# Four chained convolution layers, one image after another: a new order of ScalarE's and VectorE's work at the seam of two images

## Chip, cores and metric

One core of a Trainium2 chip runs the whole program. The metric is the device time of one execution in microseconds. Profile times are counted from the span's start.

## What is computed

The input x is 16 images of 32 channels of 256 x 256, in float32. Four layers follow each other, each with a residual:

```python
x = x + L0_conv(_gn(x), ...)   # spectral: 16 x 16 low modes
x = x + L1_conv(_gn(x), ...)   # spectral: 32 x 32 low modes
x = x + L2_conv(_gn(x), W, b)  # 3 x 3 convolution, zero padding
x = x + L3_conv(_gn(x), weight)  # 5 x 5 convolution, reflected padding (written with fft2)
```

`_gn` is a group normalisation with groups of 2 channels: subtract the group's mean over its 2 x 256 x 256 values and divide by sqrt(variance + 1e-5).

## The kernel before

A first part (to about 880 us) handles the spectra of the two spectral layers for all images. The part that matters here, `spatial`, goes over the 16 images in turn. Five engines run their own programs, ordered by semaphores. In the code the layers' convolutions are called 3 (the 3 x 3 one, `conv3`) and 5 (the 5 x 5 one, `conv5`), and the normalised input of the 5 x 5 one is `n3`.

**TensorE.** Per image b it issues the 3 x 3 convolution of image b (33 steps, `three`), then the last two of 16 steps of the 5 x 5 convolution of image b-1 (`late`, steps 14 and 15), then the first 14 steps of image b (`main`). Two row groups of the array, r = 0 and r = 1, work side by side; r = 1 runs 24 slots behind r = 0. A slot is one matmul for each half of the columns. One planner writes the order of the single queue with a clock of its own: 215 ns for a slot, 108 ns for a synthesis or DFT part (`TIME5`, `TIME_WAVE`). The 5 x 5 steps go in pairs, each pair as SHARED, SHARED, EVEN, EVEN, ODD, ODD units. On r = 0 the two SHARED units of the first pair of main begin at slots 0 and 6, the EVEN units at slots 18 and 27. The inverse-DFT synthesis of the next image's input is mixed in, from slot 4 on; its part before slot 6 is three instructions on r = 0. The queue of TensorE is strict: a wait holds all that is behind it, on both row groups. In queue order stand: the end of both late SHARED units, the matmul of the moments (L1368), the matmul of the constant (L1375), the end of the late EVEN unit of step 14, main slot 0, slot 4, the end of the late EVEN unit of step 15, slot 6, and much later the late ODD units.

What the slots of main wait for: slot 0 for the deferred shared part of step 14 (bank 0 free), for three high sums and for `w5_high`; slot 2 for `w5_ready`; slot 4 for `const4_ready` (the synthesis uses bank 6, as the constant did) and for three low sums; slot 6 for the deferred shared part of step 15 (bank 1 free) and five high sums; slot 14 for five low sums; the EVEN units for the even parts of steps 14 and 15 and for three or five pieces of n3.

**ScalarE.** In `take_x3` it evicts the 33 steps of the 3 x 3 convolution (L1588, L1589) and, every fourth step, the high half of a wave part (`wave_part`, L1563). Then in `conv5`: the square root of the variance (L1626), three high sums (`sums3`, L1599), the high half of the 5 x 5 weights (L1632), five pieces of n3 (`normalise3`, L1609) with sum 3 before piece 4 and sum 4 after it, and then a list sorted by due times (`due`), which begins with the deferred evictions `take_shared(b-1, 14)` and `take_shared(b-1, 15)` (L1621).

**VectorE.** It takes the statistics of the 3 x 3 result (L1718) with the low half of the wave parts (L1688), makes mean and 1/std (L1758 to L1770), the 5 x 5 weights (L1784 to L1791), the low half of each sum (L1775) and of each piece (L1799), the constant `const4` (L1819), and the even and odd output parts (`take_x4`, L1807). Each piece n+1 on ScalarE waits for the low half of piece n, since n3 is written over x3 in place. Each low half waits for its high half.

**GpSimd.** `add_phases(n)` (L1521) makes sum n from x3 with two buffers, so add n waits for the low half of sum n-2.

The sums' ring has 12 places and one repeated row. Where a sum begins at place 0 it is written in two instructions: with image numbers 1, 4, 7, ... this is sum 2, with 2, 5, 8, ... sum 4, and with 0, 3, 6, ... neither of the first five.

Of the kernel before, what the change touches and what calls it, by code (L numbers as in the profile page):

```python
# [969 lines left out]
def spatial(nc, B, x, waves, turns, spectrum, y, bank, std2, rstd2, bias2, group_sum, centre_sb, w3, w5, w3_t, w5_centre,  # L970
# [11 lines left out]
    with own:  # L982
# [89 lines left out]
        S1 = 2 * MAIN + 1 + (BLOCKS - 4 * MAIN) // 2 + 1  # L1072
        S2 = STEPS + 1
        UNITS = 3 * STEPS5
        BANKS3 = [7, 0, 1, 2, 3, 4, 5] * 4 + [7, 2, 3, 4, 5]
        FREE3 = 2
        PRODUCTS = ((0, 0), (1, 0), (0, 1))
# [479 lines left out]
        @block.scalar  # L1557
        def _(act):
            def wave_part(b, t, banks=1):
                act.wait_ge(wave_summed, b * WAVES + t + 2)  # L1560
                for e in range(2):
                    src = wave_bank(t, banks)[HALF * e:HALF * (e + 1), :].rearrange("p (n y l) -> p n y l", n=2, l=RUN)
                    last = nc.scalar.activation(wave_v[0:HALF, t, e], src, ACT.Copy)  # L1563
                last.then_inc(wave_high, 1)

            def normalise2(b, s):


                act.wait_ge(x2_ready, b * STEPS + s + 3)
                nc.scalar.activation(n2[:, 2 * s + 1:2 * s + 3, 0, 1:W + 1], x2[(b * STEPS + s) % RING][:], ACT.Copy,  # L1570
                                     scale=rstd2_b[:]).then_inc(n2_high, 1)

            def take_x3(b, with_prev, with_next):

                act.wait_ge(image_ready, b * 3 + 2)
                if with_prev:
                    act.wait_ge(n3_low, b * S1 + 1)
                    act.wait_ge(sum_ready, b * S2)
                if with_next:
                    wave_part(b + 1, 0)  # L1580
                for s in range(STEPS3):
                    if s == STEPS3 - 1:
                        nc.scalar.activation(warm[:], eps[:], ACT.Sqrt)
                    rows, of = (2, P) if s < STEPS3 - 1 else (1, C)
                    src = bank[BANKS3[s]][0:of, 0:rows * W].rearrange("p (i k f) -> p i f k", i=rows, f=2)
                    act.wait_ge(conv3_done, b * STEPS3 + s + 1)
                    at = slice(2 * s + SHIFT, 2 * s + rows + SHIFT)
                    nc.scalar.activation(x3[0:of, at, 0:K], src[:, :, 0], ACT.Identity, bias=bias2_b[0:of])  # L1588
                    nc.scalar.activation(x3[0:of, at, PHASE + 1:PHASE + 1 + K], src[:, :, 1], ACT.Identity,  # L1589
                                         bias=bias2_b[0:of]).then_inc(x3_ready, 1)  # L1590
                    if with_next and s % 4 == 3 and s // 4 + 1 < WAVES:
                        wave_part(b + 1, s // 4 + 1)

            def sums3(b, n):
                act.wait_ge(sum_ready, b * S2 + n + 1)
                if read_s(b, n):
                    act.wait_ge(conv5_done, read_s(b, n))
                for to, rows in places_s(b, n):
                    last = nc.scalar.activation(s3[:, to:to + rows, 0, 0:K + 1], sums[n % SUMS][:, 0:rows, 0:K + 1],  # L1599
                                                ACT.Copy, scale=rstd3[:])  # L1600
                last.then_inc(s3_high, 1)

            def normalise3(b, n):

                tail, to, at, rows = place3(n)
                act.wait_ge(n3_low, b * S1 + n + 1)
                if tail and b:
                    act.wait_ge(conv5_done, b * UNITS)
                nc.scalar.activation((n3_tail if tail else n3)[:, to:to + rows, 0, :], x3[:, at + SHIFT:at + SHIFT + rows, :],  # L1609
                                     ACT.Copy, scale=rstd3[:]).then_inc(n3_high, 1)  # L1610

            def take_shared(b, s, old):
                if old and s == MAIN:
                    act.wait_ge(tail_ready, b * 2 + 2)
                if not old and s == 0:
                    act.wait_ge(const4_ready, b + 1)
                const = const4_tail if old else const4
                act.wait_ge(conv5_done, b * UNITS + (unit_at(s, SHARED) + 1))
                if b or s >= 2:
                    act.wait_ge(x4_ready, b * STEPS5 + (s - 1))  # L1620
                nc.scalar.activation(shared[s % 2][:].rearrange("p i k -> p (i k)"), bank[s % 2][:], ACT.Identity,  # L1621
                                     bias=const[:]).then_inc(shared_ready, 1)

            def conv5(b, with_prev, with_next):
                act.wait_ge(var3_ready, b + 1)
                nc.scalar.activation(std3[:], var3[:], ACT.Sqrt, bias=eps[:]).then_inc(std3_ready, 1)  # L1626

                act.wait_ge(rstd3_ready, b + 1)
                for n in range(3):
                    sums3(b, n)  # L1630
                act.wait_ge(centre5_ready, b + 1)
                nc.scalar.activation(changed(0), centre5.rearrange("p t (a m) -> p t a m", a=2), ACT.Copy).then_inc(w5_high, 1)  # L1632
                act.wait_ge(reflected, b + 1)
                for n in range(AHEAD):
                    if n > 3:
                        sums3(b, n - 1)
                    normalise3(b, n)
                sums3(b, AHEAD - 1)
                for _, kind, n, old in due(with_prev, with_next)[0]:
                    if kind == "shared":  # L1640
                        take_shared(b - 1 if old else b, n, old)
                    if kind == "sums":
                        sums3(b, n)
                    if kind == "layer3":
                        normalise3(b, n)
                    if kind == "layer2":
                        normalise2(b + 1, n)

            act.sem_inc(x3_ready, FREE3)
            for t in range(WAVES):  # L1650
                wave_part(0, t, 2)
            for s in range(STEPS):
                normalise2(0, s)

            for k, images in enumerate(splits(B)):
                act.wait_ge(written[k], 16 * SPEC_STORES * len(images))
            for b in range(B):
                take_x3(b, b > 0, b + 1 < B)
                conv5(b, b > 0, b + 1 < B)
            for s in range(MAIN, STEPS5):  # L1660
                take_shared(B - 1, s, True)

        @block.vector
        def _(dve):
            STAT_LINKS = 7

            def image_rstd(b):
                nc.vector.tensor_copy(rstd2_b[:], rstd2[:, bass.ds(b, 1)]).then_inc(image_ready, 1)
                dve.wait_ge(image_ready, b * 3 + 1)
# [41 lines left out]
            def statistics(b, with_next):  # L1711
# [14 lines left out]
                for g in range(EARLY):  # L1726
                    last = take(g, lambda f: records_early[:, 2 * g + f, :])
                    if g == 0:
                        for f, of in enumerate((EVENS, ODDS)):
                            for part in (slice(C, 2 * C), slice(HALF, P)):  # L1730
                                last = nc.vector.bn_stats(records_late[part, late(2 * PER3 + f)], x3[part, SHIFT, of])
                    if with_next and g % 4 == 3 and g // 4 + 1 < WAVES:
                        wave_part(b + 1, g // 4 + 1)
                last.then_inc(stat_step, 1)
                dve.wait_ge(stat_step, b * STAT_LINKS + 1)
# [5 lines left out]
                for u in range(PER3):  # L1741
                    g = EARLY + u
                    take(g, lambda f: records_late[:, late(2 * u + f)])
                    if with_next and g % 4 == 3 and g // 4 + 1 < WAVES:
                        wave_part(b + 1, g // 4 + 1)
                dve.wait_ge(x3_ready, b * STEPS3 + (STEPS3 + FREE3))
                for f, of in enumerate((EVENS, ODDS)):
# [31 lines left out]
            def weights5(b):  # L1779

                if b:
# [5 lines left out]
                                               less_std3[:], w5_centre[:, 1:3], ALU.mult,  # L1787
                                               ALU.add).then_inc(centre5_ready, 1)
                sums3(b, 0)
                dve.wait_ge(w5_high, b + 1)  # L1790
                nc.vector.tensor_tensor(changed(1), centre5.rearrange("p t (a m) -> p t a m", a=2), changed(0),  # L1791
                                        ALU.subtract).then_inc(w5_ready, 1)
# [17 lines left out]
            def conv5(b, with_prev, with_next):  # L1810
                weights5(b)
                for n in range(1, 3):
                    sums3(b, n)
                for n in range(AHEAD - 1):
                    normalise3(b, n)
                    if n == 2:
                        sums3(b, 3)
                dve.wait_ge(const_summed, b + 1)
                nc.vector.tensor_scalar(const4[:], bank[6][:, 0:1], -1.0, None, ALU.mult).then_inc(const4_ready, 1)  # L1819
                normalise3(b, AHEAD - 1)  # L1820
                sums3(b, AHEAD - 1)
                if with_next:
                    image_rstd(b + 1)
                for _, kind, n, old in due(with_prev, with_next)[1]:
                    if kind in ("even", "odd"):
                        take_x4(b - 1 if old else b, n, EVEN if kind == "even" else ODD)
                    if kind == "sums":
                        sums3(b, n)
# [71 lines left out]
```

## Time and profile before

| | before |
|---|---|
| median of 3 runs | 4398.36 us (4396.42 to 4405.07) |
| profiled execution, its own time | 4398.18 us |
| its span | 4396.4 us |
| mean granted TensorE clock | 0.935 |
| TensorE, VectorE, ScalarE, GpSimd busy | 91%, 68%, 51%, 18% |

A row of a timeline gives the start, the length, the engine, the line, what is written from what with its shape, how many instructions are merged, and in brackets the idle time before with its releaser. L numbers are lines of the kernel. The granted clock is 1.00 at 2.4 GHz and 0.50 at 1.2 GHz. One image takes about 222 us, and there are 15 seams at which an image has a predecessor.

### The profile page before, as it was taken

How to read it: one execution, taken by the hardware profiler on the slowest of the kernel's cores; microseconds unless marked ns; L12 is line 12 of the kernel's file. 1: busy time of each engine (PE TensorE's matmuls, PEld its weight loads, DVE VectorE, ACT ScalarE, POOL GpSimd, SP SyncE). 2: the span in 40 equal slices, each digit the busy share in tenths (PEclk: the TensorE clock that was granted, in tenths of full speed). 3: DMA queues.
4: the chain of work that ended last, by engine and by line, in shares of the span. 5: the costliest groups of instructions: out<-in, count | busy, mean ns of one | idle time of the engine just before them, and what ended most of it. 6: DMA issues, size and time to landing. Idle time of an engine off the chain costs nothing.

```text
span 4396.4 us, 171388 instructions
## 1 busy us (share of the span) xinstructions
PE 4015.4 (91%) x74524; PEld 3311.6 (75%) x74524; DVE 2989.9 (68%) x5002; ACT 2259.9 (51%) x3954; POOL 791.7 (18%) x1107
## 2 busy tenths in 40 slices
PE   6999784589999999999999999999999999999999
PEld 6999663368686878686868686868686969696857
DVE  7999796467676767676767676757575757575744
ACT  7888584244444444454444444444444444454433
POOL 4444301011111111111111111111111111111111
PEclk8999855689999999999999999999999999999999
DMA  8888512423232324242424141414141414150402
GB/s 280 283 279 283 155 48 59 115 53 100 63 100 60 103 57 106 54 109 50 113 49 115 46 117 46 117 45 118 42 121 38 125 34 129 31 132 24 125 24 69
DMA packets 524340, 441.37 MB, mean 100 GB/s; under 512 B 119009, under 2 KB 521441, under 8 KB 523617
## 3 DMA queue, kind: packets, MB, share of 16 engines
q1 hardware_dynamic: 523680, 431.54, 35.8%
q8 instruction: 541, 8.86, 0.8%
q14 instruction: 119, 0.97, 0.1%
HBM read 288.72 MB, written 142.61 MB: 98 GB/s over the span
## 4 chain that ended last, share of the span: by engine, by line
PE 76%; DVE 3%; ACT 1%; issue 1%; SPq 1%; DMA 1%; POOL 0%; ACTq 0%; POOLq 0%; DVEq 0%
PE bank L1356 49%; PE bank L1308 23%; PE bank L1259 3%; PE bank L1248 1%; DVE x L1799 1%; SPq L1169 1%; DVE s L1775 1%; ACT x L1609 1%; DMA x<-x_in 0%; ACT s L1599 0%; SPq L120 0%; POOL sums L1521 0%; DVE w L1791 0%; DVE n L1703 0%; ACT shared L1621 0%
## 5 line engine op out<-in xcount | busy, mean ns | idle before, releaser
L1356 PE MATMUL bank<-x,w 64*64 64x512 f16 x24192 | 2025.7, 377 | 0.0
L1356 PEld LDWEIGHTS bank<-x,w 64*64 64x64 f16 x24192 | 1222.2, 105 | 154.9 <-issue 0.9
L1356 PE MATMUL bank<-s,w 64*64 64x512 f16 x8832 | 1177.0, 385 | 147.8 <-ACT shared L1621 136.0
L1308 PE MATMUL bank<-n,w 64*64 64x512 f16 x18576 | 1191.6, 376 | 3.6 <-DVE x L1697 3.6
L1259 PE MATMUL bank<-waves_sb,wave 64*64 64x256 f16 x7680 | 1094.5, 270 | 6.2 <-DVE const L1819 6.2
L1308 PEld LDWEIGHTS bank<-n,w 64*64 64x64 f16 x18576 | 769.4, 106 | 249.4 <-issue 9.9
L1259 PEld LDWEIGHTS bank<-waves_sb,wave 64*64 64x64 f16 x7680 | 795.1, 191 | 48.3 <-issue 10.3
L1521 POOL TENSOR_TENSOR sums<-x 128x258 f32<-128x258 f32 x528 | 426.4, 810 | 1808.7 <-DVE s L1775 1808.7
L1356 PEld LDWEIGHTS bank<-s,w 64*64 64x64 f16 x8832 | 544.9, 107 | 224.6 <-issue 171.4
L1570 ACT ACTIVATE n<-x,rstd_b 128x512 f16<-128x512 f32 x512 | 368.5, 720 | 574.2 <-DVE x L1697 573.7
L1718 DVE BATCH_NORM_STATS2 shared<-x 128x6 f32<-128x256 f32 (+1 forms) x832 | 309.4, 414 | 385.0 <-ACT x L1589 381.8
L1588 ACT ACTIVATE x<-bank,bias_b 128x256 f32<-128x256 f32 x528 | 248.3, 470 | 572.9 <-PE bank L1308 568.4
L1807 DVE TENSOR_TENSOR x<-bank,shared 128x512 f32<-128x512 f32 x512 | 358.3, 700 | 251.1 <-PE bank L1356 247.1
L1609 ACT ACTIVATE x<-x,rstd 128x520 f16<-128x520 f32 (+1 forms) x464 | 332.7, 717 | 353.1 <-DVE x L1799 352.8
L1697 DVE TENSOR_TENSOR x<-bank,x 128x512 f32<-128x512 f32 x512 | 351.8, 687 | 203.1 <-PE bank L1259 147.8
L1703 DVE SCALAR_TENSOR_TENSOR n<-x,rstd_b,n 128x512 f16<-128x512 f32 x512 | 412.1, 805 | 111.7 <-ACT n L1570 105.3
L269 PE MATMUL bank<-t_parts,x_parts 128*128 128x64 f16 x6144 | 365.7, 237 | 30.6 <-DVE x_parts L383 18.1
L1799 DVE SCALAR_TENSOR_TENSOR x<-x,rstd 128x520 f16<-128x520 f32 (+1 forms) x464 | 367.5, 792 | 37.8 <-ACT x L1609 37.3
L269 PEld LDWEIGHTS bank<-t_parts,x_parts 128*128 128x128 f16 x6144 | 362.5, 115 | 31.8 <-issue 31.1
L1356 PE MATMUL bank<-n_tail,w 64*64 64x512 f16 x2688 | 340.2, 394 | 0.0
L1775 DVE SCALAR_TENSOR_TENSOR s<-sums,rstd,s 128x258 f16<-128x258 f32 (+1 forms) x613 | 286.9, 486 | 59.7 <-ACT s L1599 59.7
L1599 ACT ACTIVATE s<-sums,rstd 128x258 f16<-128x258 f32 (+1 forms) x613 | 287.3, 485 | 28.7 <-POOL sums L1521 18.6
(184 smaller groups left out, 4158.1 us busy)
## 6 DMA issues: line engine op xcount, KB each, us to landing
x_chunk<-x_in SPq DMA_DIRECT2D x128, 1024.0 KB, 7.6
x<-x_in SPq DMA_DIRECT2D x2048, 64.0 KB, 2.0
y_out<-x SPq DMA_DIRECT2D x1024, 128.0 KB, 2.4
spec_parts<-spectrum_dram SPq DMA_DIRECT2D x64, 128.0 KB
coeff<-coeff_r_in SPq DMA_DIRECT2D x8, 512.0 KB, 3.8
coeff<-coeff_i_in SPq DMA_DIRECT2D x8, 512.0 KB, 4.9
spectrum_dram<-spec SPq DMA_DIRECT2D x16, 256.0 KB, 2.9
spectrum_dram<-diagonal SPq DMA_DIRECT2D x16, 256.0 KB, 3.1
```

Of the source, the lines that this page charges most:

```text
L269: last = nc.tensor.matmul(out, parts[k][:, xp, yh, c, P * xh:P * (xh + 1)], t_parts[:, tp, yh, :].rearrange("p (r g q) -> p q r g", r=2, q ...
L1259: last = nc.tensor.matmul(bank[6 + s % 2][halves(j), W * n:W * (n + 1)], lhs, waves_sb[halves(r), part, :], start=(r == 0 and n == 0 and p ...
L1308: done = nc.tensor.matmul(bank[BANKS3[s]][halves(j), 0:rows * W], w3[halves(r), wh, a, d, :], n2[halves(r), at:at + rows, xh, d:d + W], st ...
L1356: done = nc.tensor.matmul(bank[on][halves(j), :], w[halves(r), wh, a, t, :], src[halves(r), at:at + 4, xh, k:k + K], start=(r == 0 and fir ...
L1521: nc.gpsimd.tensor_tensor(sums[n % SUMS][:, 0:rows, 0:K + 1], v[:, :, 0:K + 1], v[:, :, PHASE + 1:2 * PHASE], ALU.add).then_inc(sum_ready, 1)
L1570: nc.scalar.activation(n2[:, 2 * s + 1:2 * s + 3, 0, 1:W + 1], x2[(b * STEPS + s) % RING][:], ACT.Copy, scale=rstd2_b[:]).then_inc(n2_high, 1)
L1609: nc.scalar.activation((n3_tail if tail else n3)[:, to:to + rows, 0, :], x3[:, at + SHIFT:at + SHIFT + rows, :], ACT.Copy, scale=rstd3[:]) ...
L1697: nc.vector.tensor_tensor(place, bank[(6 if b else 4) + s % 2][:], place, ALU.add).then_inc(x2_ready, 1)
L1703: nc.vector.scalar_tensor_tensor(high_low[:, :, 1, 1:W + 1], x2[(b * STEPS + s) % RING][:], rstd2_b[:], high_low[:, :, 0, 1:W + 1], ALU.mu ...
L1775: last = nc.vector.scalar_tensor_tensor(s3[:, to:to + rows, 1, 0:K + 1], sums[n % SUMS][:, 0:rows, 0:K + 1], rstd3[:], s3[:, to:to + rows, ...
L1799: nc.vector.scalar_tensor_tensor(dst[:, :, 1, :], x3[:, at + SHIFT:at + SHIFT + rows, :], rstd3[:], dst[:, :, 0, :], ALU.mult, ALU.subtrac ...
L1807: nc.vector.tensor_tensor(x4[s % 2][:, :, q - EVEN:W:2], bank[2 * q + s % 2][:].rearrange("p (i k) -> p i k", k=K), shared[s % 2][:], ALU. ...
```

## The change

Three edits. In `conv5` of ScalarE the two deferred evictions of the image before stand first, ahead of the square root; they wait for the second link of the statistics, since their buffer holds the early records. Behind 1/std ScalarE makes sums 0 and 1, then piece 0, the high half of the weights, sum 2, then pieces 1 to 4. In `conv5` of VectorE piece 0 comes before the low half of the weights, `const4` right after piece 1, the even part of the deferred step 14 before piece 2, sum 3 after piece 3, and the even part of step 15 before piece 4. In the 3 x 3 stage both engines take each wave part one step earlier (s % 4 == 2 for 3).

```diff
--- before.py
+++ after.py
@@ -1072,6 +1072,7 @@
         S1 = 2 * MAIN + 1 + (BLOCKS - 4 * MAIN) // 2 + 1
         S2 = STEPS + 1
         UNITS = 3 * STEPS5
+        STAT_LINKS = 7
         BANKS3 = [7, 0, 1, 2, 3, 4, 5] * 4 + [7, 2, 3, 4, 5]
         FREE3 = 2
         PRODUCTS = ((0, 0), (1, 0), (0, 1))
@@ -1588,7 +1589,7 @@
                     nc.scalar.activation(x3[0:of, at, 0:K], src[:, :, 0], ACT.Identity, bias=bias2_b[0:of])
                     nc.scalar.activation(x3[0:of, at, PHASE + 1:PHASE + 1 + K], src[:, :, 1], ACT.Identity,
                                          bias=bias2_b[0:of]).then_inc(x3_ready, 1)
-                    if with_next and s % 4 == 3 and s // 4 + 1 < WAVES:
+                    if with_next and s % 4 == 2 and s // 4 + 1 < WAVES:
                         wave_part(b + 1, s // 4 + 1)
 
             def sums3(b, n):
@@ -1622,23 +1623,29 @@
                                      bias=const[:]).then_inc(shared_ready, 1)
 
             def conv5(b, with_prev, with_next):
+                if with_prev:
+                    act.wait_ge(stat_step, b * STAT_LINKS + 2)
+                    for s in range(MAIN, STEPS5):
+                        take_shared(b - 1, s, True)
                 act.wait_ge(var3_ready, b + 1)
                 nc.scalar.activation(std3[:], var3[:], ACT.Sqrt, bias=eps[:]).then_inc(std3_ready, 1)
 
                 act.wait_ge(rstd3_ready, b + 1)
-                for n in range(3):
-                    sums3(b, n)
+                act.wait_ge(reflected, b + 1)
+                sums3(b, 0)
+                sums3(b, 1)
+                normalise3(b, 0)
                 act.wait_ge(centre5_ready, b + 1)
                 nc.scalar.activation(changed(0), centre5.rearrange("p t (a m) -> p t a m", a=2), ACT.Copy).then_inc(w5_high, 1)
-                act.wait_ge(reflected, b + 1)
-                for n in range(AHEAD):
+                sums3(b, 2)
+                for n in range(1, AHEAD):
                     if n > 3:
                         sums3(b, n - 1)
                     normalise3(b, n)
                 sums3(b, AHEAD - 1)
                 for _, kind, n, old in due(with_prev, with_next)[0]:
-                    if kind == "shared":
-                        take_shared(b - 1 if old else b, n, old)
+                    if kind == "shared" and not old:
+                        take_shared(b, n, False)
                     if kind == "sums":
                         sums3(b, n)
                     if kind == "layer3":
@@ -1662,8 +1669,6 @@
 
         @block.vector
         def _(dve):
-            STAT_LINKS = 7
-
             def image_rstd(b):
                 nc.vector.tensor_copy(rstd2_b[:], rstd2[:, bass.ds(b, 1)]).then_inc(image_ready, 1)
                 dve.wait_ge(image_ready, b * 3 + 1)
@@ -1729,7 +1734,7 @@
                         for f, of in enumerate((EVENS, ODDS)):
                             for part in (slice(C, 2 * C), slice(HALF, P)):
                                 last = nc.vector.bn_stats(records_late[part, late(2 * PER3 + f)], x3[part, SHIFT, of])
-                    if with_next and g % 4 == 3 and g // 4 + 1 < WAVES:
+                    if with_next and g % 4 == 2 and g // 4 + 1 < WAVES:
                         wave_part(b + 1, g // 4 + 1)
                 last.then_inc(stat_step, 1)
                 dve.wait_ge(stat_step, b * STAT_LINKS + 1)
@@ -1741,7 +1746,7 @@
                 for u in range(PER3):
                     g = EARLY + u
                     take(g, lambda f: records_late[:, late(2 * u + f)])
-                    if with_next and g % 4 == 3 and g // 4 + 1 < WAVES:
+                    if with_next and g % 4 == 2 and g // 4 + 1 < WAVES:
                         wave_part(b + 1, g // 4 + 1)
                 dve.wait_ge(x3_ready, b * STEPS3 + (STEPS3 + FREE3))
                 for f, of in enumerate((EVENS, ODDS)):
@@ -1787,6 +1792,7 @@
                                                less_std3[:], w5_centre[:, 1:3], ALU.mult,
                                                ALU.add).then_inc(centre5_ready, 1)
                 sums3(b, 0)
+                normalise3(b, 0)
                 dve.wait_ge(w5_high, b + 1)
                 nc.vector.tensor_tensor(changed(1), centre5.rearrange("p t (a m) -> p t a m", a=2), changed(0),
                                         ALU.subtract).then_inc(w5_ready, 1)
@@ -1811,18 +1817,22 @@
                 weights5(b)
                 for n in range(1, 3):
                     sums3(b, n)
-                for n in range(AHEAD - 1):
-                    normalise3(b, n)
-                    if n == 2:
-                        sums3(b, 3)
+                normalise3(b, 1)
                 dve.wait_ge(const_summed, b + 1)
                 nc.vector.tensor_scalar(const4[:], bank[6][:, 0:1], -1.0, None, ALU.mult).then_inc(const4_ready, 1)
+                if with_prev:
+                    take_x4(b - 1, MAIN, EVEN)
+                normalise3(b, 2)
+                normalise3(b, 3)
+                sums3(b, 3)
+                if with_prev:
+                    take_x4(b - 1, MAIN + 1, EVEN)
                 normalise3(b, AHEAD - 1)
                 sums3(b, AHEAD - 1)
                 if with_next:
                     image_rstd(b + 1)
                 for _, kind, n, old in due(with_prev, with_next)[1]:
-                    if kind in ("even", "odd"):
+                    if kind == "odd" or kind == "even" and not old:
                         take_x4(b - 1 if old else b, n, EVEN if kind == "even" else ODD)
                     if kind == "sums":
                         sums3(b, n)
```

## Rows read from the trace of the kernel before

**Rows 1.** The page, busy time, share of the span and instructions of each engine.
```profile
PE 4015.4 (91%) x74524; PEld 3311.6 (75%) x74524; DVE 2989.9 (68%) x5002; ACT 2259.9 (51%) x3954; POOL 791.7 (18%) x1107
```

**Rows 2.** Waits of TensorE from the second image: us in total, times, longest.
```profile
PE bank L1356 <- ACT shared L1621: 136.0, 14, 10.0
PE bank L1356 <- issue: 9.4, 1, 9.4
```

**Rows 3.** Timeline of ScalarE, one seam: start, duration, instruction, idle before and its releaser.
```profile
2250.79 0.29 ACT L1626 ACTIVATE std<-var,eps 128x1 f32<-128x1 f32 x1 [4.63 <-DVE var L1765]
2251.57 0.92 ACT L1599 ACTIVATE s<-sums,rstd 128x258 f16<-128x258 f32 x2 [0.48 <-DVE shift L1770]
2253.55 0.51 ACT L1599 ACTIVATE s<-sums,rstd 128x258 f16<-128x258 f32 x1 [1.07 <-POOL sums L1521]
2253.97 0.51 ACT L1632 ACTIVATE w<-x 128x384 f16<-128x384 f32 x1
2254.38 0.71 ACT L1609 ACTIVATE x<-x,rstd 128x520 f16<-128x520 f32 x1
...
2263.14 0.50 ACT L1599 ACTIVATE s<-sums,rstd 128x258 f16<-128x258 f32 x1
2263.54 1.24 ACT L1621 ACTIVATE shared<-bank,const_tail 128x512 f32<-128x512 f32 x2
```

**Rows 4.** Timeline of VectorE, the same seam.
```profile
2252.12 0.49 DVE L1775 SCALAR_TENSOR_TENSOR s<-sums,rstd,s 128x258 f16<-128x258 f32 x1
2254.51 0.56 DVE L1791 TENSOR_TENSOR w<-x,w 128x384 f16<-128x384 f32 x1 [1.90 <-ACT w L1632]
2254.98 0.88 DVE L1775 SCALAR_TENSOR_TENSOR s<-sums,rstd,s 128x258 f16<-128x258 f32 x2
2255.78 1.22 DVE L1799 SCALAR_TENSOR_TENSOR x<-x,rstd 128x520 f16<-128x520 f32 x1
2257.80 0.76 DVE L1799 SCALAR_TENSOR_TENSOR x<-x,rstd 128x520 f16<-128x520 f32 x1 [0.80 <-ACT x L1609]
...
2261.31 0.49 DVE L1775 SCALAR_TENSOR_TENSOR s<-sums,rstd,s 128x258 f16<-128x258 f32 x1 [1.20 <-ACT s L1599]
...
2264.52 0.69 DVE L1807 TENSOR_TENSOR x<-bank,shared 128x512 f32<-128x512 f32 x1
```

**Rows 5.** Timeline of GpSimd, the same seam.
```profile
2252.79 0.73 POOL L1521 TENSOR_TENSOR sums<-x 128x258 f32<-128x258 f32 x1 [5.69 <-DVE s L1775]
2255.64 1.94 POOL L1521 TENSOR_TENSOR sums<-x 128x258 f32<-128x258 f32 x2 [2.13 <-DVE s L1775]
```

**Rows 6.** Timelines: first image (ScalarE, then TensorE), then the same seam (TensorE).
```profile
922.53 0.92 ACT L1599 ACTIVATE s<-sums,rstd 128x258 f16<-128x258 f32 x2 [0.48 <-DVE shift L1770]
...
933.65 0.49 PE L1259 MATMUL bank<-waves_sb,wave 64*64 64x256 f16 x2 [6.15 <-DVE const L1819]
...
2248.45 0.38 PE L1356 MATMUL bank<-s,w 64*64 64x512 f16 x2
...
2264.30 0.64 PE L1356 MATMUL bank<-s,w 64*64 64x512 f16 x2 [9.41 <-ACT shared L1621]
```

**Rows 7.** Windows: stretch, its us, busy time by engine, PEclk, DMA share, GB/s.
```profile
940.00:942.00 2.00, 2.00 (x22) 1.32 (x20) 0.00 (x0) 0.00 (x0) 0.00 (x0) 0.50 0.00 0
...
2256.00:2258.00 2.00, 0.00 (x0) 0.00 (x0) 1.20 (x2) 0.73 (x1) 1.59 (x2) 0.93 0.00 0
...
2267.00:2268.00 1.00, 1.00 (x18) 0.82 (x14) 0.69 (x1) 0.00 (x0) 0.00 (x0) 0.52 0.00 0
...
4255.30:4261.00 5.70, 5.64 (x56) 2.85 (x60) 1.47 (x3) 0.94 (x2) 0.73 (x1) 0.50 0.01 3
```

**Rows 8.** Timelines of TensorE and ScalarE in the 3x3 stage before that seam.
```profile
2190.91 0.27 PE L1248 MATMUL bank<-turns_sb,spec_parts 64*64 64x256 f16 x2
...
2193.18 0.47 ACT L1588 ACTIVATE x<-bank,bias_b 128x256 f32<-128x256 f32 x1 [1.23 <-PE bank L1308]
...
2193.91 1.19 ACT L1563 ACTIVATE wave<-bank 64x512 f16<-64x512 f32 x2
```

## The prediction

> **What bounds the kernel.** First the page: TensorE is busy 91% of the span, VectorE 68%, ScalarE 51% [rows 1]. So only what stops or slows TensorE counts. Then the waits, TensorE's own from the second image on: almost the whole of its idle time is one wait per seam, 14 on ScalarE's L1621 and a 15th of the same length put down to "issue", 136.0 + 9.4 = 145.4 us, 9.7 each [rows 2]. Then the timelines of one seam (the one at 2264 us; I use its times below) by engine [rows 3 to 6]. TensorE resumes at 2264.30 after 9.41 us idle, so it stopped at 2254.89 [rows 6]; what released it is the pair of deferred evictions on ScalarE at 2263.54, 1.24 us [rows 3]. They are short, but stand at the end of ScalarE's program for the seam, behind the whole chain of sums and input pieces. Last the granted clock: the mean of 2256 to 2258 is 0.93, so it falls from 1.00 (2.4 GHz) to 0.50 (1.2 GHz) at about 2257.7, 2.8 us after the stop. The matmuls at the resume take 0.64 against 0.38 before [rows 6], and the 0.52 of 2267 to 2268 puts the rise at about 2267.95, some 3.6 us after the resume [rows 7].
>
> **Deferred shared parts ahead of the chain.** The last matmuls of the late SHARED units start at 2248.45 and take 0.38 [rows 6], so the second unit is done by about 2249.0. ScalarE has been idle for 4.63 us when Sqrt starts at 2250.79 [rows 3]. Unit 14 is done six slots of 0.215 before unit 15, so its eviction (1.24 for two, 0.65 each) fits before, and the second ends at about 2249.7. That is 1.1 us ahead of Sqrt: cost nothing, the cover being ScalarE's idle time; each 0.1 us beyond it would cost 0.1 per seam. Sqrt's row starts 0.04 after the variance although Identity evictions ran just before it, so Identity between warm-up and Sqrt brings no delay. All else that the two evictions wait for (the statistics' first aggregate, the tail's constant, older output parts) is microseconds old. The wait that held TensorE is gone; next in its queue is what matters.
>
> **What holds TensorE next.** Slot 0 of main asks for three sums' high halves and the 5x5 weights' high half, which come at 2254.06 and now 2253.5: in time. Slot 2 asks for w5_ready, slot 4 for const4 (with the first synthesis) and three low sums, and slot 6, the first of step 1's SHARED unit, for five high sums (s3_high at 2s+3). Before, sum 4 ended at 2263.14 + 0.50 = 2263.64, only 0.57 ahead of the evictions [rows 3]. So the question is how much earlier sum 4 becomes.
>
> Step by step, all durations from [rows 3 to 5]. ScalarE: sums 0 and 1 start at 2251.57, 0.41 apart; piece 0 follows at 2252.39 and ends at 2253.10 (0.71; before it started at 2254.38). Weights' high half 2253.01 to 2253.52. Sum 2 cannot move, since GpSimd adds it 2252.79 to 2253.52: 2253.55 to 2254.06. VectorE: piece 0 can begin at 2253.13, but GpSimd's add still runs. The row nearest to that is piece 0 of before, 1.22 against 0.76 for piece 1, with GpSimd's adds (released by sum 1) beside it. I take it to wait for the add's end: 2253.53 + 0.76 = 2254.29. Without that it would be 2253.89; with the whole 1.22, 2254.35.
> (The Trainium skill, "SBUF — State Buffer", section "SBUF: two separate sides", says a VectorE operation with two SBUF inputs and a GpSimd operation reading SBUF exclude each other for a whole instruction. It speaks against this change, since it puts piece 0 into the add's shadow: by it the end is 2254.29, by no contention 2253.89, 0.4 x 15 = 6 us of the total. The 1.22 row agrees.)
> Then the weights' low half to 2254.78 (0.56), sums 1 and 2 to 2255.55 (0.88), that is the order of before shifted by 0.29 (before the weights began at 2254.51, now 2254.22). Piece 1 on VectorE then starts at 2255.49 in place of 2255.78 and, with GpSimd's next adds beside it as piece 0 had, takes 1.22: 2256.71. const4 at 2256.77, the even part of step 14 (0.69) to 2257.4.
> ScalarE's piece 2 is 2256.73 to 2257.46, which hides that even part; VectorE's 2257.49 to 2258.25; piece 3 2258.27 to 2259.00 and to 2259.79. Sum 3 no longer stands before VectorE's piece 3 (before, VectorE idled 1.20 at 2261.31 for its high half). ScalarE's piece 4 is 2259.81 to 2260.54, sum 4 2260.44 to 2260.94. If the even part were not hidden it would add 0.69.
>
> **The sum of one seam.** TensorE resumes 0.09 after its release (2264.30 against 2264.21). Before: slot 0 at 2264.30. After: slot 6 at 2261.03, 3.27 us earlier, with six slots and three synthesis parts already issued: 6 x 0.215 + 3 x 0.108 = 1.61. const4 stops it at slot 4 from about 2255.3 (slot 0 issues one matmul length, 0.38, before 2254.89, and four slots are 0.86) to 2256.85, but those slots are through by about 2257.6, inside the longer wait, so it costs nothing extra (alone it would cost 1.5). Gain 4.88. Where the ring wraps inside sum 2 (5 of the 15 seams, the 9.97 us stalls) the extra piece now costs once and no longer delays twice: about 0.3 more, so the mean is 4.98. The last seam has no synthesis, 0.3 less.
>
> **The clock.** Before, half speed after the resume costs half its length: 3.6 us here, 1.8; at the last seam still 0.50 up to 4261, 5.7 us after the resume, 2.9 [rows 7]. After, TensorE has two stops, recorded as about 1.1 and 3.0 us. In the seam shown the fall came 2.8 us after the stop; 3.0 is just beyond that, with another stop shortly before: I expect the fall, and the same price after the resume. Bounds: no fall gives 1.7 more per seam, the long form of the last seam takes 1.2.
>
> **The other edits.** wave_part one step earlier: TensorE ends its DFT part at 2190.91 + 0.27 = 2191.18, and ScalarE then idles 1.23 us before the eviction at 2193.18, from 2191.95 on; the wave part (1.19, of before at 2193.91) fits into that gap [rows 8]. No new wait; cost and gain nothing, as TensorE does not wait in the 3x3 stage. Were it late there, evictions have several banks of slack. On VectorE it shifts 1.39 us of work in a stage where it waits too. Step 15's even part now stands before piece 4 on VectorE (2260.1 to 2260.8); its matmuls stand in TensorE's queue ahead of slot 6, so they are done by 2257.7. Piece 4 and sum 4 follow to 2261.8; slot 14 needs the low sum at 2261.03 + 8 x 0.215 = 2262.8 at the earliest. Slack 1. No DMA is added; the stores of steps 14 and 15 wait for the odd parts, which keep their place. GpSimd's adds keep their order.
>
> **First image.** No deferred parts; TensorE stops for const4 until 933.65 and slot 6 is issued 1.5 us later, at 935.1 [rows 6]. The same chain, shifted by its sums at 922.53 in place of 2251.57, gives slot 6 at 932.0: gain 3.1.
>
> **Total.** 15 x 4.98 - 0.3 + 3.1 = 77.5 us. The profiled execution took 4398.18 (span 4396.4), the median of the runs is 4398.36: 4398.2 - 77.5 = 4320.7, 1.8% faster. Less than 0.2% (8.8 us) I count as no change.
>
> **Rivals.**
> A, the forecast: sum 4 takes over as releaser, with the old clock price. 4305 to 4333: chance 0.60.
> B, the clock stays up: the stops are cut in two and the longer is close to the length at which it fell. 15 x 1.7 = 25 more, 4295. For it speaks only that closeness: 0.13. (The Trainium skill, "TensorE: Matmul & The Clock Gate", section "HAM oscillation — how this bites in real kernels", has the gate re-throttle only over long gaps; by it a short stop could stay at full speed, and B's time would hold. The trace has no stop near 3 us to tell.)
> C, less comes through: the long low clock everywhere (15 x 1.2 = 18) or pieces 2 and 3 also beside GpSimd (2 x 0.46 x 15 = 14), or the even part uncovered (10). 4333 to 4352: 0.19.
> D, the reordered work only exchanges waits: sum 4 comes at the old time because VectorE's even parts wait for matmuls that TensorE withholds. The order of TensorE's queue speaks against it. Then only L1621's 0.57 and nothing of the head start remain: 8.5 us, 4390, within the measurement: 0.03.
> E, slower: short bursts between stops keep the clock at 1.2 GHz long after the resume, as in the first image, where 940 to 942 is still 0.50 [rows 7], at least 8 us after 933.65. Half of L us is lost; it decides from L/2 = 1.7 + 4.98, L = 13.4 us per seam; at L = 15 it is 12 us slower, 4410. The first image had one row group at work, the seams have two: 0.03.
> The remaining 0.02 is gain under A's but over D's for no cause that I name.
>
> **Range.** A, B and most of C: 4294 to 4346. Faster 0.94 (A, B, C and the nameless rest), same 0.03 (D), slower 0.03 (E).
>
> **What would show it.** Deferred evictions on ScalarE at about 1.3 and 1.9 us before Sqrt, Sqrt not later; TensorE's wait on L1621 gone, in its place L1599 about 3.0 us x15 and const4 (the line of const in VectorE's conv5) about 1.1 x14; VectorE's piece 0 about 1.15 long; PE idle per seam about 4.1; clock again 0.50 for some 3 us after the resume. Wrong, if a stop stands elsewhere (slot 14, the even units), or the seam repeats at more than 217 us.

## The result and the profile after

| | before | after |
|---|---|---|
| median | 4400.52 us (4396.42 to 4405.07, 4 runs) | 4293.34 us (4290.99 to 4293.97, 4 runs) |
| span of the profiled execution | 4396.4 us | 4291.9 us |
| mean granted TensorE clock | 0.935 | 0.943 |

The ratio is 0.9756, 95% interval 0.9744 to 0.9768: 107 us faster. I had forecast 77.5 us, and the time lies 0.7 us below my range. The seam did almost exactly what I had worked out. Of the missing 30 us, some 27 came from the edit that I had priced at nothing. One of the four executions of the kernel of experiment 6 ran in a slower state (4690.72 us, mean granted clock 0.822 against 0.953) and is left out of its comparisons.

TensorE's waits from the second image on, answering to [rows 2]: engine, line, what was waited for, us in total, times, longest.

```profile
PE bank L1357 <- issue: 47.2, 15, 4.5
PE bank L1260 <- DVE const L1822: 14.4, 14, 1.2
```

L1357 is L1356 of before. The 145.4 us are now 61.6 us. The "issue" row is the stop before slot 6: 3.1 us each. The const row is the stop of slot 4, 1.0 us each. Together that is 4.1 us per seam, the number of the prediction.

The seam at 2221 us. ScalarE, answering to [rows 3] (start, length, line, instruction, idle before):

```profile
2208.58 0.69 ACT L1622 ACTIVATE shared<-bank,const_tail 128x512 f32<-128x512 f32 x1 [2.18 <-PE bank L1357]
2209.72 0.69 ACT L1622 ACTIVATE shared<-bank,const_tail 128x512 f32<-128x512 f32 x1 [0.46 <-PE bank L1357]
2211.03 0.29 ACT L1631 ACTIVATE std<-var,eps 128x1 f32<-128x1 f32 x1 [0.62 <-DVE var L1770]
2211.81 0.92 ACT L1600 ACTIVATE s<-sums,rstd 128x258 f16<-128x258 f32 x2 [0.48 <-DVE shift L1775]
2212.63 0.72 ACT L1610 ACTIVATE x<-x,rstd 128x520 f16<-128x520 f32 x1
2213.25 0.51 ACT L1639 ACTIVATE w<-x 128x384 f16<-128x384 f32 x1
2213.80 0.52 ACT L1600 ACTIVATE s<-sums,rstd 128x258 f16<-128x258 f32 x1
...
2220.51 0.50 ACT L1600 ACTIVATE s<-sums,rstd 128x258 f16<-128x258 f32 x1
```

The two deferred evictions start 2.5 and 1.3 us ahead of Sqrt at 2211.03, which waits for the variance alone; the second ends 0.6 us ahead of it, where I had 1.1. Sum 4 ends at 2221.01. VectorE's first two pieces, the weights' low half between them, const and the first even part, answering to [rows 4]:

```profile
2213.38 0.94 DVE L1805 SCALAR_TENSOR_TENSOR x<-x,rstd 128x520 f16<-128x520 f32 x1 [0.53 <-ACT x L1610]
2214.24 0.55 DVE L1797 TENSOR_TENSOR w<-x,w 128x384 f16<-128x384 f32 x1
...
2215.51 1.22 DVE L1805 SCALAR_TENSOR_TENSOR x<-x,rstd 128x520 f16<-128x520 f32 x1
2216.65 0.15 DVE L1822 TENSOR_SCALAR const<-bank 128x1 f32<-128x1 f32 x1
2216.72 0.68 DVE L1813 TENSOR_TENSOR x<-bank,shared 128x512 f32<-128x512 f32 x1
```

Piece 0 took 0.94 here, not the 1.15 I had taken: it ended at 2214.32, 3.3 us after Sqrt began, where my chain had 3.5 (2254.29 - 2250.79). Piece 1 took the whole 1.22. TensorE's two stops, answering to [rows 6]:

```profile
2216.94 0.38 PE L1260 MATMUL bank<-waves_sb,wave 64*64 64x256 f16 x2 [0.93 <-DVE const L1822]
...
2221.11 0.60 PE L1357 MATMUL bank<-s,w 64*64 64x512 f16 x1 [2.95 <-issue]
```

Slot 6 starts 10.08 us after Sqrt began; my chain had 2261.03 - 2250.79 = 10.24. The clock, windows in the order of the columns of [rows 7], from two seams:

```profile
2218.00:2219.00 1.00, 0.17 (x3) 0.00 (x0) 0.29 (x1) 0.68 (x2) 0.00 (x0) 1.00 0.00 0
2219.00:2221.00 2.00, 0.00 (x0) 0.00 (x0) 1.92 (x4) 1.58 (x4) 0.58 (x1) 0.50 0.00 0
2221.00:2225.00 4.00, 3.89 (x44) 3.55 (x48) 1.17 (x3) 0.01 (x1) 0.88 (x2) 0.50 0.01 4
2225.00:2226.00 1.00, 1.00 (x17) 0.99 (x12) 0.50 (x1) 0.00 (x0) 0.00 (x0) 0.59 0.00 0
...
2006.50:2007.30 0.80, 0.80 (x17) 0.75 (x21) 0.80 (x3) 0.00 (x0) 0.00 (x0) 1.00 0.00 0
2007.50:2010.60 3.10, 3.10 (x40) 2.86 (x36) 0.58 (x2) 0.00 (x0) 0.73 (x1) 0.50 0.02 5
```

In the seam at 2221 the clock is at 1.2 GHz before TensorE resumes, and until about 2225.8 (0.59 in 2225 to 2226), 4.7 us after the resume. In the seam at 2006.49 it is still at 2.4 GHz for the first 0.9 us of work and falls only then, though TensorE is busy; it is back 4.3 us after the resume. Both kinds exist, 6 and 9 of the 15 seams.

Where the rest came from is in the 3x3 stage. A matmul's weights are loaded by an instruction of its own, which the profile shows as a PEld row. TensorE's DFT part makes what the next wave part evicts, in the same PSUM bank, so each DFT part waits for the wave part before it. The waits of its weight loads in the kernel before, not read out in the prediction (us in total, times, longest):

```profile
PEld bank L1248 <- issue: 42.8, 84, 0.5
```

Two such loads before, one period apart, and what the second waited for (VectorE's low half of the wave part, which ends at 2195.12 + 1.39 = 2196.51):

```profile
2188.12 0.14 PEld L1248 LDWEIGHTS bank<-turns_sb,spec_parts 64*64 64x64 f16 x2 [0.51 <-issue]
...
2195.12 1.39 DVE L1688 TENSOR_TENSOR wave<-bank,wave 64x512 f16<-64x512 f32 x2 [0.32 <-ACT wave L1563]
...
2196.63 0.14 PEld L1248 LDWEIGHTS bank<-turns_sb,spec_parts 64*64 64x64 f16 x2 [0.51 <-issue]
```

And after:

```profile
2149.45 0.11 PEld L1249 LDWEIGHTS bank<-turns_sb,spec_parts 64*64 64x64 f16 x2
...
2154.82 1.39 DVE L1693 TENSOR_TENSOR wave<-bank,wave 64x512 f16<-64x512 f32 x2 [0.32 <-ACT wave L1564]
...
2157.71 0.11 PEld L1249 LDWEIGHTS bank<-turns_sb,spec_parts 64*64 64x64 f16 x2
```

The period was 8.51 us and is 8.26. After, VectorE has finished the wave part at 2156.21, 1.5 us ahead of the load. Over the six periods from the second to the eighth DFT part of an image the difference is 51.54 - 49.57 = 1.97 us (2179.15 to 2230.69 before, 2141.17 to 2190.74 after). The six recorded waits are 3.1 us, so about two thirds of what the rows show was worth time; what became of the rest is not shown. All 15 images that have a successor have such periods, also the first, whose 3x3 stage lies ahead of the 1000 us from which the waits are counted. From the last of these loads to the stop of the seam it is 25.27 us, against 25.08 in the kernel of experiment 1, so that 0.2 us is given back: 15 x (1.97 - 0.19) = about 27 us.

### The profile page after: what moved, and what is told of

Read it like the earlier page. It is cut to its first block, busy times and chain, and to the rows that moved or that the text cites. A ratio compares the mean times of both kernels' runs of the same rounds, so it can differ in the third digit from the quotient of the medians.

```text
span 4291.9 us, 171388 instructions
## 1 busy us (share of the span) xinstructions
PE 4002.1 (93%) x74524; PEld 3504.1 (82%) x74524; DVE 2989.7 (70%) x5002; ACT 2266.4 (53%) x3954; POOL 788.5 (18%) x1107
## 4 chain that ended last, share of the span: by engine, by line
PE 77%; DVE 2%; issue 2%; SPq 1%; DMA 1%; ACT 1%; DVEq 0%
PE bank L1357 49%; PE bank L1309 24%; PE bank L1260 2%; PE bank L1249 1%; DVE x L1805 1%; SPq L1170 1%; DMA x<-x_in 1%; SPq L120 0%; ACT x L1610 0%; DVE s L1780 0%; DVE n L1708 0%; DVE w L1797 0%; DVE wave L1693 0%; PE bank L1369 0%; ACT s L1600 0%
## 5 line engine op out<-in xcount | busy, mean ns | idle before, releaser
L1357 PE MATMUL bank<-x,w 64*64 64x512 f16 x24192 | 2027.0, 377 | 0.0
L1357 PEld LDWEIGHTS bank<-x,w 64*64 64x64 f16 x24192 | 1452.5, 105 | 79.7 <-issue 0.2
L1357 PE MATMUL bank<-s,w 64*64 64x512 f16 x8832 | 1191.9, 386 | 51.2 <-issue 49.2
L1260 PE MATMUL bank<-waves_sb,wave 64*64 64x256 f16 x7680 | 1188.9, 271 | 14.9 <-DVE const L1822 14.9
L1309 PE MATMUL bank<-n,w 64*64 64x512 f16 x18576 | 1170.6, 376 | 3.6 <-DVE x L1702 3.6
L1309 PEld LDWEIGHTS bank<-n,w 64*64 64x64 f16 x18576 | 829.6, 105 | 226.7 <-issue 8.5
L1260 PEld LDWEIGHTS bank<-waves_sb,wave 64*64 64x64 f16 x7680 | 927.2, 191 | 38.3 <-issue 22.1
L1357 PEld LDWEIGHTS bank<-s,w 64*64 64x64 f16 x8832 | 653.9, 107 | 87.4 <-issue 61.5
L1357 PE MATMUL bank<-n_tail,w 64*64 64x512 f16 x2688 | 342.3, 394 | 0.0
```

The source lines that it names most:

```text
L1260: last = nc.tensor.matmul(bank[6 + s % 2][halves(j), W * n:W * (n + 1)], lhs, waves_sb[halves(r), part, :], start=(r == 0 and n == 0 and p ...
L1309: done = nc.tensor.matmul(bank[BANKS3[s]][halves(j), 0:rows * W], w3[halves(r), wh, a, d, :], n2[halves(r), at:at + rows, xh, d:d + W], st ...
L1357: done = nc.tensor.matmul(bank[on][halves(j), :], w[halves(r), wh, a, t, :], src[halves(r), at:at + 4, xh, k:k + K], start=(r == 0 and fir ...
```

## The experiments

Experiments 1 to 4 ran on one chip and 5 to 7 on another, each group beside the kernel before (4399.96 and 4399.43 us). The ratios are to the kernel before; in brackets stands the 95% interval.

**1. The wave parts back (a_waves_back).** Everything of the change but the third edit.

```diff
-                    if with_next and s % 4 == 2 and s // 4 + 1 < WAVES:
+                    if with_next and s % 4 == 3 and s // 4 + 1 < WAVES:
...
-                    if with_next and g % 4 == 2 and g // 4 + 1 < WAVES:
+                    if with_next and g % 4 == 3 and g // 4 + 1 < WAVES:
```

> The changed kernel with the wave parts of both engines back at s % 4 == 3. Theory W: in the kernel before, TensorE's DFT part waited in each of some seven periods of the 3x3 stage for VectorE's low half of the wave part (weight loads of L1248 idle 0.51 us, period 8.52 against 8.26 after), and the earlier wave parts removed that, about 1.8 us per image. Then this kernel comes out at 4293 + 27 = about 4320 us, the time that I forecast for the whole change, and the 0.51 us idles are back. Rival V: the wave parts are free, as I predicted, and the gain beyond the forecast is the clock's or the seam's: 4293 us.

Measured: 4320.66 us, ratio to before 0.9821 (0.9805 to 0.9837); the kernel before 4399.96. That is theory W, and V falls. TensorE's waits at the seam are those of the changed kernel, and the 84 waits of the weight loads are back:

```profile
PE bank L1357 <- issue: 47.1, 15, 4.5
PE bank L1260 <- DVE const L1822: 14.4, 14, 1.2
```

The same of its weight loads:

```profile
PEld bank L1249 <- issue: 42.8, 84, 0.5
```

This kernel is the change without its third edit, and its gain, 79.3 us (72 to 86 by the interval), is what my sum for the seams and the first image (77.5) was about. Its profiled span is 4318.3 us against 4291.9, 26.4 us more, which agrees with the 27 us counted from the periods. The clock has no part in that: in this kernel TensorE works 3.95 us at 1.2 GHz after the resume in the mean of the 15 seams, in the changed kernel 3.96.

**2. The wave parts alone (b_waves_only).** The kernel before with s % 4 == 2 in all three places, nothing else.

> The kernel before with only the wave parts one step earlier. Theory W: 4400 - 27 = about 4373 us, seams as before (9.4 to 10.0 us of stall). Rival V: 4400 us, no change.

Measured: 4379.17 us, ratio 0.9952 (0.9935 to 0.9968): 20.8 us faster (14 to 29 by the interval), where 27 were expected. W again; the 6 us less lie within the interval. The traces have a reason for them all the same. The stalls at the seam are as long as before, but the clock comes back later. In the kernel before it rose 2.6 to 3.8 us after the resume in 14 seams and after 6.0 in the last, 3.6 in the mean; here after 3.3 to 6.0 us, 4.7 in the mean. One of the long ones (columns as above):

```profile
2034.40:2040.00 5.60, 5.60 (x60) 3.94 (x64) 1.56 (x4) 0.47 (x1) 0.74 (x1) 0.50 0.00 0
2040.00:2041.00 1.00, 1.00 (x22) 0.93 (x18) 0.00 (x0) 0.00 (x0) 0.00 (x0) 0.79 0.00 0
```

A mean of 4.7 us in place of 3.6 costs (4.7 - 3.6) / 2 x 15 = 8 us, which is about the difference. This last step was worked out from the clock, not tested by itself.

**3. The evictions alone (c_evict_only).**

```diff
             def conv5(b, with_prev, with_next):
+                if with_prev:
+                    act.wait_ge(stat_step, b * STAT_LINKS + 2)
+                    for s in range(MAIN, STEPS5):
+                        take_shared(b - 1, s, True)
                 act.wait_ge(var3_ready, b + 1)
...
-                    if kind == "shared":
-                        take_shared(b - 1 if old else b, n, old)
+                    if kind == "shared" and not old:
+                        take_shared(b, n, False)
```

> The kernel before with only ScalarE's two deferred evictions ahead of the square root. Theory S (the releaser is handed to sum 4 and to const4): slots 0 to 3 run, const4 comes at 2262.5 and sum 4 at 2263.6 on the scale of the seam at 2264; slot 6 starts 0.55 us earlier than slot 0 did and 1.6 us of work is done ahead: 2.2 us per seam, 33 in all, about 4368 us. Rival: the evictions themselves were the cost and the reordering is decoration: 4321 us or less.

Measured: 4365.58 us, ratio 0.9922 (0.9906 to 0.9939), 34.4 us faster. That is theory S. TensorE now waits for const, in place of the evictions:

```profile
PE bank L1260 <- DVE const L1822: 97.1, 14, 7.1
PE bank L1357 <- issue: 7.1, 1, 7.1
```

The wait that was named in the profile was worth less than a third of its length, because const4 and sum 4 came just behind it.

**4. The evictions back (d_evict_back).** The changed kernel with them (and VectorE's two deferred even parts) in the list again.

> The changed kernel with the two deferred evictions (and VectorE's two even parts) back in the list behind sum 4; all the rest of the new order kept. Theory S: sum 4 ends 2.7 us earlier than in the kernel before, the evictions follow 0.57 later and release slot 0, and the 1.6 us of work ahead is lost: 2.2 us per seam slower than the changed kernel, about 4326 us, with TensorE waiting for the evictions again, 6.5 to 7 us per seam. Rival: without the evictions ahead nothing is gained at the seam, only the 27 us of the wave parts: 4373 us.

Measured: 4335.23 us, ratio 0.9855 (0.9838 to 0.9871). Reordering without the evictions is worth much by itself: 4399.96 - 4335.23 = 64.7 us, of which the wave parts are 27. The stops are as expected, 6.5 to 6.8 us, three rows of them put down to ScalarE and twelve to "issue":

```profile
PE bank L1357 <- issue: 80.4, 12, 6.8
PE bank L1357 <- ACT shared L1622: 20.4, 3, 6.8
```

It is 9 us slower than the expected 4326 (3 to 17 by the interval). TensorE works 2.7 to 5.9 us at 1.2 GHz after the resume, 4.7 in the mean of the 15 seams against 4.0 in the changed kernel, which would be some 5 us; again not tested by itself.

**5. const4 earlier (e_const_early).** Is the stop of slot 4 hidden inside that of slot 6?

```diff
-                normalise3(b, 1)
                 dve.wait_ge(const_summed, b + 1)
                 nc.vector.tensor_scalar(const4[:], bank[6][:, 0:1], -1.0, None, ALU.mult).then_inc(const4_ready, 1)
+                normalise3(b, 1)
```

> The changed kernel with const4 ahead of VectorE's piece 1 in place of behind it. Theory S: the stop of slot 4 lies inside the wait of slot 6 for the five high sums, so taking it away moves the end by nothing: 4293 us, only the stop before slot 6 grows from 3.0 to about 4.2 us. The clock may then stay low a different time after the resume: within 8 us of 4293. Rival: the stop of slot 4 costs its 1.0 us: 4278 us.

Measured: 4290.83 us, ratio 0.9758 (0.9741 to 0.9774), against 0.9756 of the changed kernel: no difference.

```profile
PE bank L1357 <- issue: 61.5, 15, 4.5
PE bank L1260 <- DVE const L1821: 2.1, 4, 0.5
```

61.5 + 2.1 = 63.6 us of stops against 61.6: the time went from one stop into the other.

**6. Sums 3 and 4 as soon as GpSimd has them (f_sums_early).** Experiment 5 and this order:

```diff
                 sums3(b, 2)
-                for n in range(1, AHEAD):
-                    if n > 3:
-                        sums3(b, n - 1)
-                    normalise3(b, n)
-                sums3(b, AHEAD - 1)
+                normalise3(b, 1)
+                sums3(b, 3)
+                normalise3(b, 2)
+                sums3(b, 4)
+                normalise3(b, 3)
+                normalise3(b, 4)
...
                 normalise3(b, 2)
+                sums3(b, 3)
+                sums3(b, 4)
                 normalise3(b, 3)
-                sums3(b, 3)
                 if with_prev:
                     take_x4(b - 1, MAIN + 1, EVEN)
-                normalise3(b, AHEAD - 1)
-                sums3(b, AHEAD - 1)
+                normalise3(b, 4)
```

> As the one before, and sums 3 and 4 taken as soon as GpSimd has them: on ScalarE sum 3 behind piece 1 and sum 4 behind piece 2, on VectorE both low halves behind piece 2. Theory S: sum 4 is TensorE's releaser, and GpSimd's sum 4 ends at 2217.3 on the scale of the seam at 2221, so slot 6 starts at about 2218.1 in place of 2221.1: 3.0 us per seam. If the clock then no longer falls in the short stop (about 1.3 us recorded), 1.9 us more: 4293 - 75 = 4218 us; if it still falls, 4247 us. Rival: slot 14 or the even units take over the wait, and little is gained: 4285 us.

Measured: 4213.69 us, ratio 0.9578 (0.9559 to 0.9598). It beats both kernels, by 80 us over the changed one and by 77 over experiment 5 on the same chip. The stops come to 1.1 us per seam, and the clock stays at 2.4 GHz through the one at 2187 and, as the last row shows, through the whole of the images' part:

```profile
PE bank L1357 <- issue: 14.7, 15, 1.4
PE bank L1260 <- DVE const L1822: 2.1, 4, 0.5
```

```profile
2185.00:2187.00 2.00, 1.15 (x23) 0.77 (x19) 1.81 (x3) 1.63 (x3) 1.45 (x2) 1.00 0.00 0
2187.00:2188.00 1.00, 0.88 (x17) 0.86 (x21) 1.00 (x3) 0.57 (x2) 0.01 (x1) 1.00 0.00 0
2188.00:2192.00 4.00, 4.00 (x88) 3.85 (x84) 3.77 (x7) 1.17 (x3) 1.95 (x2) 1.00 0.01 4
...
1000.00:4100.00 3100.00, 3083.13 (x60508) 2665.54 (x60502) 2169.39 (x4039) 1567.60 (x3019) 484.17 (x875) 1.00 0.33 84
```

So sum 4 was indeed the releaser, and stops of 0.5 to 1.4 us did not bring the clock down in any of the 15 seams. The stops shrank by 61.6 - 16.8 = 44.8 us, 3.0 per seam. The remaining 35 us or so are about the 2.0 per seam that half speed had cost (some 4 us after each resume, halved), 30 us. The other 5 were not followed up; the first seam begins 6.6 us earlier than in the changed kernel (1134.67 against 1141.22).

**7. Sums first (g_sums_first).** Experiment 6, with VectorE's low halves in the order sum 0, sum 1, piece 0, weights, sum 2, const4, piece 1, sum 3, sum 4, even part, piece 2, and ScalarE's sums 3 and 4 both before piece 2.

> As the one before, with VectorE's low halves of sums 1 and 2 right behind sum 0 and the weights, so that GpSimd's sums 3 and 4 start earlier, and both engines take sums 3 and 4 ahead of piece 2. Theory S: sum 4 comes about 1 us earlier still, TensorE's stop before slot 6 falls to about 0.5 us, the clock stays at 1.00: 15 us less than the kernel before this, about 4203 us. Rival: the pieces are late now and the EVEN units at slots 18 and 27 wait: no better than f_sums_early, about 4218 us.

Measured: 4224.47 us, ratio 0.9602 (0.9586 to 0.9618): 11 us slower than experiment 6. Its four executions (4222.81 to 4225.15) lie clear of the three of experiment 6 (4212.16 to 4213.82). The rival's sign, but not its place. Set beside experiment 6 matmul by matmul, TensorE gains 0.2 to 0.3 us at the stop of each seam, as its shorter stops should give, and in most seams it passes slots 18 and 27 with this gain still in hand. In most seams it then loses 0.2 to 2.2 us, some 20 to 24 us after the resume. There it often stops again, for up to 1.0 us, so that its row has 26 waits in place of 15:

```profile
PE bank L1357 <- issue: 17.3, 26, 1.1
```

A cause can be read from the traces. The even and odd parts come later on VectorE. In one seam of each kernel, steps 14 and 15 begin to be stored 13.6 us after Sqrt in place of 12.2. The load of the next image's rows stands behind those stores in SyncE's queue, and VectorE then waits for it:

```profile
DVE x L1703 <- DMA x<-x_in: 31.4, 15, 3.4
```

```profile
2207.70 0.69 DVE L1703 TENSOR_TENSOR x<-bank,x 128x512 f32<-128x512 f32 x1 [2.83 <-DMA x<-x_in]
```

In experiment 6 the same wait is 4.1 us in 9 times. That the later stores cause the wait, and this wait the loss of TensorE, was read from the two traces and not tried by itself.

## Why the prediction was wrong, and where it was right

- **Right: the bound and the releaser.** The evictions ahead did not delay Sqrt and removed the L1356 wait; const4 and sum 4 took over at slots 4 and 6, 1.0 and 3.1 us (I had said 1.1 and 3.0). Experiments 3, 4 and 6 each move one of them, and the time comes out 2, 9 and 4 us from what was expected. Sum 4 was placed within 0.2 us.
- **Right: const4's stop is hidden** (experiment 5).
- **Wrong, and the step that failed: "The other edits ... No new wait; cost and gain nothing, as TensorE does not wait in the 3x3 stage".** I had looked only for a new wait on ScalarE's side, and at TensorE's matmul waits, where the stage shows none. The wait was on the weight loads' rows, 42.8 us in 84 times, put down to "issue". The planner's queue has TensorE's DFT part t wait for VectorE's low half of wave part t-1, and that arrived 0.1 us before the load started, six times per image. The term of the wave parts, which stood at 0, measured 27.3 us (4320.66 - 4293.34), and 20.8 on the kernel before. With it, the sum is 4398.2 - 77.5 - 27.3 = 4293.4. That this meets the measured time to 0.1 us is luck, since each ratio is known to some 5 or 7 us only, and the clock, below, and the seams each miss by a few us.
- **About right in total: the clock.** I took the price after the resume as unchanged. It fell in all 15 seams, in 9 of them only after TensorE had resumed, and stayed low for 3.4 us of work there and some 4.8 in the other 6: (9 x 3.4 + 6 x 4.8) / 15 / 2 = 2.0 us per seam against 1.8 before, 3 us in all to the bad. Rival B, whose 4295 the result resembles, did not happen. The median alone would speak for it; the profile refutes it. My sentence that the trace of before has no stop near 3 us was too quick: in its first image, where one row group was at work, TensorE stopped at 918.38 for 2.20 us and the clock fell at 919.71, 1.3 us into that stop, which spoke against B.
- **Piece 0 beside GpSimd's add** took 0.94, between my bounds of 0.76 and 1.22. The end of the piece came about 0.2 us earlier than by waiting for the add's end. Piece 1 took 1.22 as in the kernel before. What I left out of the range was the chance that an edit costed at nothing gains.

## To carry to other kernels

Read the waits of the weight loads as well as those of the matmuls, and compare the period of a steady stage with the matmuls it holds: here six waits of half a microsecond each, put down to "issue", hid 2 us per image. After removing a wait, list what every following slot of the in-order queue asks for, and move the last of those first; here that was worth 80 us more than the change itself. A stop short enough to leave the clock alone gives back more than its length: in experiment 6 the stops shrank by 44.8 us and the kernel gained 80.

## What the runs showed of the hardware

In the changed kernel the granted clock fell after TensorE had resumed in 9 of the 15 seams: in the one at 2006.49 TensorE worked 0.9 us at 1.00 and then ran at 0.50 for 3.4 us, though nothing held it. In the kernel of experiment 1, whose stops are the same, it fell 0.5 to 2.0 us before the resume in all 15, and the time worked at 0.50 was the same in the mean, 3.95 against 3.96 us.

Equally long stalls were followed by different low stretches: behind those of 9.7 us the clock rose 3.1 to 3.5 us after the resume in the kernel before and 5.8 to 6.0 us after it in experiment 2. By my reckoning that cost experiment 2 some 8 us and experiment 4 some 5, about as much as this measurement can tell. A change that only shifts the time between seams can therefore look like a small gain or loss.

Stops of 0.5 to 1.4 us in 15 seams left the clock at 1.00 throughout (experiment 6).
